# One pass in place of two in a feed-forward product, with a shorter weight recombination and an earlier weight load

### What is the reference?

```python
soft = sigmoid(pweight) - sigmoid(nweight)                # (2048, 2048, 4 bits)
weight = einsum('oin,n->oi', soft, exps * sigmoid(mask_weight)) * scale[0]
xn = layernorm(x)                                         # x: 8 x 2048 x 2048
g = silu(einsum('bsi,oi->bso', xn, weight) + bias)        # feed-forward branch
# recurrent branch: 16 heads of width 128, blocks of 256 tokens
q, k, v = split(silu(xn @ w_qkv.T))
o = blockwise_decayed_linear_attention(q, k, v)
s = (sigmoid(xn @ w_gate.T) * norm_w * rms_normalised(o)) @ w_out.T
out = x + s * g
```

### Which lines change?

Three parts. The feed-forward product runs over all 16 weight chunks in one accumulation, and ScalarE applies Silu from PSUM; the partial sums in DRAM and their buffers are gone. The weight recombination subtracts the two sigmoids in bf16 first and then does one fp32 multiply-accumulate, in place of two. The first head's projection weights are loaded at the start of the program, into a buffer of their own, instead of after the feed-forward product.

```diff
+    tok_wq0 = sch.op("G", lambda e: e.dma_start(
+        out=wq_sb0[:].rearrange("p (c j) -> p c j", j=384),
+        in_=wqkvT_ap[0].rearrange("(c p) j -> p c j", p=128)),
+        inc=True, sem="wq0")
...
+                    tok_comb[(ui, 0)] = sch.op("V",
+                        (lambda ui, sp: lambda e: e.tensor_sub(
+                            out=sgp[sp][:], in0=sgp[sp][:], in1=sgn[sp][:]))(ui, sp),
+                        waits=[tok_sig[(ui, 0)], tok_sig[(ui, 1)]],
+                        hard=[tok_comb.get((ui - 2, 1))], inc=True)
...
-                    tok_comb[(ui, 1)] = sch.op("V",
-                        (lambda ui, n, ws, sp: lambda e: e.scalar_tensor_tensor(
-                            out=Wacc[:, ws:ws + HD2], in0=sgn[sp][:],
-                            scalar=cneg[:, n:n + 1],
-                            in1=Wacc[:, ws:ws + HD2],
-                            op0=ALU.mult, op1=ALU.add))(ui, n, ws, sp),
...
-                        for ic in range(8):
+                        for ic in range(NFC):
...
-                                     start=(ic == 0), stop=(ic == 7))
+                                     start=(ic == 0), stop=(ic == NFC - 1))
...
-                    waits=[tok_wchunk[7], tok_p1v.get(gidx - 4),
+                    waits=[tok_wffn, tok_gse.get(gidx - 4),
...
-                tok_p1v[gidx] = sch.op("V",
-                    (lambda pbank, bse: lambda e: e.tensor_copy(
-                        out=pg_st[bse][:], in_=pbank[:]))(pbank, bse),
...
-                        out=gpart_dram[fc, :, tg * 512:(tg + 1) * 512],
...
-                        in_=gpart_dram[fc, :, half * 1024:(half + 1) * 1024]))(fc, half, hb2),
...
-                        out=g_sum[bse][:], in0=pbank[:],
-                        in1=pgfc[hb2][:, (tg % 2) * 512:(tg % 2 + 1) * 512],
-                        op=ALU.add))(pbank, bse, hb2, tg),
...
-                        out=g_st[bse][:], in_=g_sum[bse][:], func=AF.Silu,
-                        bias=biasW[:, fc:fc + 1]))(fc, bse),
+                        out=g_st[bse][:], in_=pbank[:], func=AF.Silu,
+                        bias=biasW[:, fc:fc + 1]))(fc, tg, pbank, bse),
...
-        tok_wq[0] = sch.op("G", lambda e: e.dma_start(
-            out=wq_sb[0][:].rearrange("p (c j) -> p c j", j=384),
-            in_=wqkvT_ap[0].rearrange("(c p) j -> p c j", p=128)),
-            waits=tok_ffn_done + [tok_gsd[NH - 1]], inc=True, sem="wq0")
+        tok_wq[0] = tok_wq0
```

More of the change, by code:

```diff
@@ L104, in build_program @@
     g_dram = nc.dram_tensor("g_scr", [NFC, 128, T], BF16, kind="Internal").ap()
-    gpart_dram = nc.dram_tensor("gp_scr", [NFC, 128, T], F32, kind="Internal").ap()
     gate_dram = nc.dram_tensor("gate_scr", [NH, 128, T], BF16, kind="Internal").ap()
@@ L160, in build_program @@
     xnT = esABC.enter_context(nc.sbuf_tensor("xnT", [128, NFC * T], BF16))
+    wq_sb0 = esABC.enter_context(nc.sbuf_tensor("wq_sb0", [128, NFC * 384], BF16))
     esPN = contextlib.ExitStack()
@@ L272, in build_program @@
         g_st = [sbB(f"g_st{i}", (128, 512), BF16) for i in range(2)]
-        pg_st = [sbB(f"pg_st{i}", (128, 512), F32) for i in range(2)]
-        pgfc = [sbB(f"pgfc{i}", (128, T // 2), F32) for i in range(2)]
-        g_sum = pg_st
         btmp = sbB("btmp", (128, NH * NBITS), F32)
@@ L397, in emit_pn_chunk @@
                             out=sgp[sp][:], in_=pnbg[bg][:], func=AF.Sigmoid))(ui, bg, sp),
-                        waits=[tok_pn[(ui, 0)], tok_comb.get((ui - 2, 0))], inc=True)
+                        waits=[tok_pn[(ui, 0)], tok_comb.get((ui - 2, 1))], inc=True)
                     ws = hf * HD2
+                    tok_sig[(ui, 1)] = sch.op("S",
+                        (lambda ui, bq, sp: lambda e: e.activation(
+                            out=sgn[sp][:], in_=pnbg[bq][:], func=AF.Sigmoid))(ui, bq, sp),
+                        waits=[tok_pn[(ui, 1)], tok_comb.get((ui - 2, 0))], inc=True)
+                    tok_comb[(ui, 0)] = sch.op("V",
[3 more added lines that the diff above has]
+                        hard=[tok_comb.get((ui - 2, 1))], inc=True)
                     if n == 0:
-                        tok_comb[(ui, 0)] = sch.op("V",
+                        tok_comb[(ui, 1)] = sch.op("V",
                             (lambda ui, ws, sp: lambda e: e.tensor_scalar_mul(
@@ L404, in emit_pn_chunk @@
                                 scalar1=cpos[:, 0:1]))(ui, ws, sp),
-                            waits=[tok_sig[(ui, 0)]],
-                            hard=[tcneg, prev_cast], inc=True)
+                            hard=[tok_comb[(ui, 0)], tcneg, prev_cast], inc=True)
                     else:
-                        tok_comb[(ui, 0)] = sch.op("V",
+                        tok_comb[(ui, 1)] = sch.op("V",
                             (lambda ui, n, ws, sp: lambda e: e.scalar_tensor_tensor(
@@ L413, in emit_pn_chunk @@
                                 op0=ALU.mult, op1=ALU.add))(ui, n, ws, sp),
[L414 to L419, removed]
-                    tok_comb[(ui, 1)] = sch.op("V",
-                        (lambda ui, n, ws, sp: lambda e: e.scalar_tensor_tensor(
-                            out=Wacc[:, ws:ws + HD2], in0=sgn[sp][:],
-                            scalar=cneg[:, n:n + 1],
-                            in1=Wacc[:, ws:ws + HD2],
-                            op0=ALU.mult, op1=ALU.add))(ui, n, ws, sp),
-                        waits=[tok_sig[(ui, 1)]],
-                        hard=[tok_comb[(ui, 0)]], inc=True)
+                            hard=[tok_comb[(ui, 0)], tok_comb.get((ui - 1, 1))], inc=True)
             tok_wchunk[ic] = sch.op("V", (lambda ic: lambda e: e.tensor_copy(
@@ L447, in build_program @@
         tok_gse = {}
-        tok_p1v = {}
-        tok_p1s = {}
-        tok_p2v = {}
         for fc in range(NFC):
@@ L454, in build_program, with mmfn @@
                 pbank = (pfA + pS)[gidx % 4]
-                def mmfn1(fc, tg, pbank):
+                def mmfn(fc, tg, pbank):
                     def f(e):
-                        for ic in range(8):
+                        for ic in range(NFC):
                             r = e.matmul(pbank[:],
@@ L461, in f @@
                                      xnT[:, ic * T + tg * 512: ic * T + tg * 512 + 512],
-                                     start=(ic == 0), stop=(ic == 7))
+                                     start=(ic == 0), stop=(ic == NFC - 1))
                         return r
                     return f
-                tmm_ = sch.op("T", mmfn1(fc, tg, pbank),
-                    waits=[tok_wchunk[7], tok_p1v.get(gidx - 4),
+                tmm_ = sch.op("T", mmfn(fc, tg, pbank),
+                    waits=[tok_wffn, tok_gse.get(gidx - 4),
@@ L467, in build_program @@
                            tok_last_gate_ev if gidx < 4 else None], inc=True)
                 bse = gidx % 2
-                tok_p1v[gidx] = sch.op("V",
-                    (lambda pbank, bse: lambda e: e.tensor_copy(
-                        out=pg_st[bse][:], in_=pbank[:]))(pbank, bse),
-                    waits=[tmm_, tok_p1s.get(gidx - 2)], inc=True)
-                tok_p1s[gidx] = sch.op("Q",
-                    (lambda fc, tg, bse: lambda e: e.dma_start(
-                        out=gpart_dram[fc, :, tg * 512:(tg + 1) * 512],
-                        in_=pg_st[bse][:]))(fc, tg, bse),
-                    waits=[tok_p1v[gidx]], inc=True, sem=f"gp{bse}")
@@ L478, in build_program @@
[L478 to L486, removed]
-                        in_=gpart_dram[fc, :, half * 1024:(half + 1) * 1024]))(fc, half, hb2),
[L488 to L513, removed]
-                        out=g_sum[bse][:], in0=pbank[:],
-                        in1=pgfc[hb2][:, (tg % 2) * 512:(tg % 2 + 1) * 512],
-                        op=ALU.add))(pbank, bse, hb2, tg),
-                    waits=[tmm_, tok_gfl[(fc, half)], tok_gse.get(gidx - 2),
-                           tok_p1s[NFC * NTG - 1] if gidx < 2 else None,
-                           tok_p1s[NFC * NTG - 2] if gidx < 2 else None], inc=True)
@@ L520, in build_program @@
                 tok_gse[gidx] = sch.op("S",
-                    (lambda fc, bse: lambda e: e.activation(
-                        out=g_st[bse][:], in_=g_sum[bse][:], func=AF.Silu,
-                        bias=biasW[:, fc:fc + 1]))(fc, bse),
-                    waits=[tok_p2v[gidx], tbias, tok_gev.get(gidx - 2)], inc=True)
+                    (lambda fc, tg, pbank, bse: lambda e: e.activation(
+                        out=g_st[bse][:], in_=pbank[:], func=AF.Silu,
+                        bias=biasW[:, fc:fc + 1]))(fc, tg, pbank, bse),
@@ L525, in build_program @@
+                    waits=[tmm_, tbias, tok_gev.get(gidx - 2)], inc=True)
                 tok_gev[gidx] = sch.op("Q",
@@ L544, in sbC @@
             return esC.enter_context(nc.sbuf_tensor(name, list(shape), dtype))
-        wq_sb = [sbC(f"wq_sb{i}", (128, NFC * 384), BF16) for i in range(2)]
```

(1 more changed line is left out.)

### Where does the old version spend its time?

The page is one execution under the profiler, slowest core; times in us unless marked ns, Lnnn a source line. Parts: engine busy times, 40 slices in busy tenths (PEclk is TensorE's granted clock), DMA queues, the critical chain, the costliest instruction groups (busy, mean ns, idle before and its releaser), DMA issues.

```text
span 2508.0 us, 23615 instructions; the slowest of 8 cores (2484.5 to 2508.0 us)
## 1 busy us (share of the span) xinstructions
PE 1659.5 (66%) x7928; PEld 769.8 (31%) x7928; DVE 1029.0 (41%) x1741; ACT 568.6 (23%) x827; POOL 191.8 (8%) x308
## 2 busy tenths in 40 slices
PE   1111544345569967558888888888888888267987
PEld 1110221122224322224343334333443443123433
DVE  4556465666653322213333333333333333624454
ACT  2225455655540022331111111111111111100000
POOL 0002222322210000000000000000000000110000
PEclk9999777777779988779999999999999999578999
DMA  6219999999963444601222222222222110399544
GB/s 159 101 51 117 143 160 155 144 159 160 158 124 150 138 143 147 151 0 26 43 43 42 42 42 43 43 42 42 43 43 42 31 29 5 112 186 177 162 156 159
DMA packets 184343, 245.36 MB, mean 98 GB/s; under 512 B 75552, under 2 KB 116512, under 8 KB 180128
## 3 DMA queue, kind: packets, MB, share of 16 engines
q0 software_dynamic: 135936, 109.07, 32.9%
q1 hardware_dynamic: 48288, 134.79, 16.4%
HBM read 294.15 MB, written 58.72 MB: 141 GB/s over the span
## 4 chain that ended last, share of the span: by engine, by line
PE 36%; DMA 35%; DVE 12%; issue 8%; ACT 7%; SPq 1%; DVEq 0%; POOL 0%; ACTq 0%; POOLq 0%
PE pfA L640 28%; DMA pnbg<-nwT 14%; DMA xT_fc<-xT 5%; DMA pgfc<-gp_scr 3%; DMA gp_scr<-pg_st 3%; DMA pnbg<-pwT 3%; DMA outT<-outb 2%; ACT sq_b L785 2%; DVE sT_b L736 2%; DMA wout_sb<-woutT 2%; PE pT L672 2%; DMA g_scr<-g_st 1%; DVE mneg_c L193 1%; PE pT L241 1%; ACT g_st L521 1%
## 5 line engine op out<-in xcount | busy, mean ns | idle before, releaser
L640 PE MATMUL pfA<-xnT,wq_sb 128*128 128x512 bf16 x3072 | 724.6, 391 | 52.7 <-ACT q_dim L656 26.4
L640 PEld LDWEIGHTS pfA<-xnT,wq_sb 128*128 128x128 bf16 x3072 | 299.4, 100 | 413.5 <-issue 94.4
L353 PE MATMUL pfA<-xnT,wg_sb 128*128 128x512 bf16 x512 | 145.0, 453 | 310.8 <-ACT gate_stA L363 247.8
L736 DVE TENSOR_TENSOR sT_b<-pS,decT_all 128x512 bf16<-128x512 f32 x128 | 88.3, 690 | 320.2 <-PE pS L724 320.2
L421 DVE SCALAR_TENSOR_TENSOR Wacc<-sgn,cneg,Wacc 128x1024 f32<-128x1024 bf16 x128 | 164.4, 1284 | 79.4 <-ACT sgn L417 73.4
L793 DVE SCALAR_TENSOR_TENSOR O_st<-pO,csb,gate_h 128x256 bf16<-128x256 f32 x128 | 61.9, 483 | 308.0 <-ACT sq_b L785 306.5
L353 PEld LDWEIGHTS pfA<-xnT,wg_sb 128*128 128x128 bf16 x512 | 56.5, 112 | 399.0 <-issue 360.4
L396 ACT ACTIVATE sgp<-pnbg 128x1024 bf16<-128x1024 bf16 x128 | 135.2, 1056 | 133.2 <-DMA pnbg<-pwT 124.5
L957 PE MATMUL pfA<-O_sb,wout_sb 128*128 128x512 bf16 x512 | 129.9, 413 | 53.2 <-DVE s L965 41.9
L417 ACT ACTIVATE sgn<-pnbg 128x1024 bf16<-128x1024 bf16 x128 | 135.2, 1056 | 95.0 <-DMA pnbg<-nwT 74.6
L409 DVE SCALAR_TENSOR_TENSOR Wacc<-sgp,cpos,Wacc 128x1024 f32<-128x1024 bf16 x96 | 123.3, 1284 | 20.1 <-ACT sgp L396 11.4
(11 more groups left out here) (113 smaller groups left out, 1701.8 us busy)
## 6 DMA issues: line engine op xcount, KB each, us to landing
pnbg<-pwT POOLq DMA_DIRECT2D x128, 256.0 KB, 13.4
pnbg<-nwT POOLq DMA_DIRECT2D x128, 256.0 KB, 13.5
wq_sb<-wqkvT POOLq DMA_DIRECT2D x16, 1536.0 KB, 14.0
xtile<-x SPq DMA_DIRECT2D x16, 1024.0 KB, 5.8
gp_scr<-pg_st SPq DMA_DIRECT2D x64, 256.0 KB, 2.4
pgfc<-gp_scr SPq DMA_DIRECT2D x32, 512.0 KB, 5.6
xT_fc<-xT SPq DMA_DIRECT2D x16, 1024.0 KB, 7.3
outT<-outb SPq DMA_DIRECT2D x64, 256.0 KB, 3.2
```

The source lines that it names most:

```text
L353: r = e.matmul(pbank[:], wg_sb[b][:, fc * HD:(fc + 1) * HD], xnT[:, fc * T + tg * 512: fc * T + tg * 512 + 512], start=(fc == 0), stop=(fc ...
L640: r = e.matmul(pfA[par][:], wq_sb[hb][:, fc * 384 + sel * 128: fc * 384 + (sel + 1) * 128], xnT[:, fc * T + tg * 512: fc * T + tg * 512 + ...
L736: tst = sch.op("V", (lambda h, jp: lambda e: e.tensor_tensor(out=sT_b[:, jp * 512:(jp + 1) * 512], in0=pS[jp][:], in1=decT_all[:, h * 512: ...
```

### How fast was the old version?

| | |
|---|---|
| time, median of 3 (lowest to highest) | 2516.62 us (2510.51 to 2586.64) |
| the profiled execution's own time | 2509.59 us |
| its span, slowest core | 2508.0 us (cores 2484.5 to 2508.0) |
| TensorE matmul busy | 1659.5 us, 66% of the span |
| VectorE busy | 1029.0 us, 41% |
| ScalarE busy | 568.6 us, 23% |
| chain that ended last | PE 36%, DMA 35%, DVE 12%, issue 8%, ACT 7% |
| DMA traffic counted | 245.36 MB |

### Did it help?

The edit saved 3.2% of the run time.

The changed kernel takes 2437.78 us (median of 10, 2427.49 to 2540.93) against 2517.01 us for the kernel before, run beside it. The ratio is 0.9683 with an interval of 0.9663 to 0.9703: it is faster by 79 us, 3.2%. Ratios here leave out executions in which one die ran at a lower clock; such executions are in the highest times.

What follows compares the result with a forecast made beforehand. The prediction took full DMA engines to bound the weight stream and the partial sums' DRAM round trip the feed-forward product. From some 2513 us, minus 68 plus 2 gave 2447 us, range 2428 to 2466.

Steps and rivals of the forecast that it cites:

- The product, bounded by the round trip, then by TensorE: Feed-forward product: 298 us, bounded by partial sums' trip through DRAM, becomes about 230 us in one TensorE-bound pass, minus 68 us.
- The shorter recombination, counted as 0: Weight stream: DMA engines are full, so taking one of two fp32 multiply-accumulates off waiting VectorE gains 0 us.
- The early weight load, counted as 0 where its wait goes: First projections: with weights there early, the first two groups just wait longer for ScalarE's 16 decay tables, gain 0.
- 2 us on the load: Program start: the early load shares DMA engines with the first activation tiles, 0 to 5 us later, 2 taken.
- The way to no gain, a lower clock in the one-pass product: Feed-forward product: a third of 1024 matmuls at half clock brings back 73 us, ending at 2520 us; called unlikely.

### Why was the prediction right, and where its terms were off?

The forecast of 2447 us, from 2428 to 2466, held: 2437.78 us were measured. The main cause of the gain is that the feed-forward product no longer stores its partial sums to DRAM and reads them back: from its first matmul to the join behind its last store it took 301.2 us before and 224.4 us after, on the mean of the cores (the join is a small VectorE copy that waits for that store), and these 76.8 us are the change of the mean span, 77.2 us. With the one-pass product alone, and the two other parts of the change left out, the time was 0.9660 (0.9615 to 0.9705) of the kernel before, against 0.9683 (0.9663 to 0.9703) for the whole change.

**The product, bounded by the round trip, then by TensorE: right in mechanism, mis-sized by 9 us.** The forecast had the product bound by the trip of the partial sums to DRAM and back, and in one pass by TensorE. With two passes kept and only the store and the read-back left out (so that half of the sum is missing), the stretch took 226.3 us: the trip cost the time, not the second set of evictions and adds. I reckoned 298 us before and 230 after, minus 68; it was minus 76.8. On the side before I read one core; the eight range from 293.8 to 306.5 us. On the side after I took 3.55 us for a group of 16 matmuls, between a single group's 3.61 and the 3.44 that follow from 509 matmuls in 109.55 us of the first pass; 64 groups took 220.8 us, 3.45 each, so the long window was the better measure. The 2513 us that the sum started from were 4 us below the 2517.01 measured beside the changed kernel, which offset part of this.

**What the round trip waited for, which the forecast left unsaid.** The first pass lost little, with its matmuls in 117.3 us against 110.3 without the trip; the second took 168.5, and the remaining 10 us of the trip's 75 lie behind the two passes. In the second pass the read of the next block's sums stood behind the last store of the block before in SyncE's order, and that store waited for Silu. With the same traffic and only the reads issued earlier the second pass took 140.4 us, and the whole kernel 0.9859 (0.9815 to 0.9902) of its time. What was left there stood mostly with the result stores, on which Silu waits before it fills one of its two buffers again: on the slowest core these stores held 72% of the chain that ended last in the second pass, and 19% before. The Trainium skill says in DMA: Bandwidth & Descriptors, section Anatomy of one DMA — SWDGE (gpsimd) path, whose subject is a DMA issued by GpSimd, that a DMA's semaphore wait is spent on the issuing sequencer, before dispatch; by that rule a store that waits holds back the reads behind it. The trace agrees for SyncE, with a Silu that ended at 975.45 us, its store issued at 975.51 and the read at 976.03, right behind it.

**The shorter recombination, counted as 0: right.** Alone it left the kernel at 0.9995 (0.9962 to 1.0028) of its time, although VectorE was busy 218.43 us in place of 279.05 in 470 us of the weight stream. ScalarE waited for the loads, and VectorE for ScalarE (247 us in place of 186), at a DMA share of 1.08. The saving of work itself is real: 692 ns for the subtraction in bf16 against 1284 for the multiply-accumulate. The Trainium skill, VectorE: DVE Perf Modes, in its perf-mode tier table, gives a tensor-tensor operation in bf16 twice the rate of one in fp32. The trace agrees as far as it goes: it has no fp32 subtraction of that size, but the fp32 addition in the output product, with half as many columns (128x512 against 128x1024), took the same 692 ns.

**The early weight load, counted as 0 where its wait goes: right, and for the reason given.** The first eviction of a projection came 50.6 us behind the join with the load early and 50.3 us with the load late (the one-pass product alone), for ScalarE has 16 decay tables of 2.98 us to make first. With one table in place of 16 (15 left out) the two differ: all projections of the first head run from the join on with the early load, and start 15.3 us behind it with the late one. At the start of the program I had put 2 us on the load, which the runs can't tell from chance. On the mean of the cores the product started 0.8 us later than before, and 0.2 us later with the early load than with the late one in the two kernels with one table; but with the load late in every case the start ranged from 729.8 to 739.5 us over the runs.

**The way to no gain, a lower clock in the one-pass product, did not come.** The granted clock was 1.00 from 748 to 960 us, and the matmuls filled 210.83 of these 212 us.

### What carries over to other kernels?

Price a removed spill (partial sums sent to DRAM and read back) by the stretch it stands in: read the time from the first matmul to the join, set the matmuls against it at the rate of a long undisturbed window rather than of a single group, and take the mean of the cores, not one of them. Before crediting the other parts of a change, look at what ends last in their place: here DMA engines that are full beside VectorE, and a chain of small tables on ScalarE that stands ahead of the evictions. A spill that must stay should have its read-backs issued ahead of stores that wait, which gave back 30 us of the stretch here; after that the result stores, through two buffers, were what ended last.

### What did the runs show that I had not expected?

The two-pass product differed from core to core by 12.7 us (293.8 to 306.5), while the one-pass product took 224.1 to 225.5 us on every core. The cores' finish was uneven where DRAM was waited for, and even where TensorE was.

The 16 small tables are worth 45 us: with one of them made (15 left out) and the early load kept, the mean time from the join to the end fell from 1456.5 to 1411.6 us. That is over half of what the whole change gained, in a stretch where TensorE has all it needs but the eviction of two banks.
